# A fused four-layer kernel: graph keys on column tiles, the MLP's second product in four pieces, and orders of their own for filling and draining

## The chip, the cores and the metric

The kernel runs on one core of one Trainium2 chip. The metric is the device time of one execution in microseconds; the time before is a median of three runs. A core has five engines that run side by side, each with its own list of instructions: TensorE (PE, with the weight loads shown as PEld), VectorE (DVE), ScalarE (ACT), GpSimd (POOL) and SyncE (SP), which here issues the DMA transfers. An engine works through its list in order, so an instruction that waits for a semaphore holds everything behind it.

## The reference

Sixteen batch items (256 tokens by 256 features, fp32) pass through four conditioned layers. Cut to what is computed:

```python
# layer 0: low-rank products with weights made from the condition
y = gelu((x @ a1) @ bb1.T);  x = (y @ a2) @ bb2.T + x
# layer 1: graph attention on the first 20 tokens, two directions
self_feat = concat(x, q) @ W_self.T + b_self            # q: the condition
for d in range(2):
    qh, kh = self_feat @ Wq[d].T, self_feat[:, :20] @ Wk[d].T    # 16 heads of 16
    w = softmax(where(adj_d > 0, qh.kh / 4, NEG) + bias_d)
    output += (w @ self_feat[:, :20]) @ Wout[d] + bout[d]
x = x + relu(self_feat + output)
# layer 2: a transformer block, modulated by the condition
x = x + g_msa * (attention(modulate(ln(x))) @ Wo + bo)
x = x + g_mlp * (gelu(modulate(ln(x)) @ W1 + b1) @ W2 + b2)
# layer 3: linear attention
q, k = softmax(q, features), softmax(k, tokens)
x = x + gate * (silu(modulate(ln(q @ (k.T @ v)))) @ out_W + out_b)
```

## The kernel before

All weights stay in SBUF (`W`, 128 partitions), loaded at the start. An item is handled in three parts, and three items are in work at once. Part F ("first") is layer 0, the graph layer and the start of layer 2, up to its queries and keys. Part A is the rest of layer 2: the split of queries and keys into bf16 parts, their way through DRAM into `stack`, the softmax maxima (`m0` to `m7`), the exponentials (`e0` to `e7`), the value products (`p0` to `p3`), the output product and the MLP. Part L is layer 3. Part N loads the next item's input.

A phase is one pass over an order list. `run` unrolls eighteen phases: one with N alone, one with F alone (item 0), one with A of item 0 and F of item 1 (called the second phase here), fourteen steady ones with A, L and F of three neighbouring items, one with A and L (the last but one), one with L alone (the last). The stretch of the first phases before item 0's first matmul is the setup, which makes the low-rank weights and loads data.

The order within a phase is written out by hand in `ORDER`, one list for each engine, used in every phase. An entry as `F:gk` is the stage `gk` of part F. Entries of a part that the phase lacks are skipped. Some letters have a rule: `M` (the modulation parameters of all items, computed once) runs only in the phase with F alone; `K` entries are fillers, matmuls of the identity whose result nobody reads, which run only where F or L is alone; `BUSY` says how many there are at each (4 or 8). Fillers `A:d0` to `A:d4`, four matmuls each, run with every part A. Waits are counters: each stage waits for the named steps of other engines and raises its own.

The steps that matter here:

- `F:gk` on TensorE (`gat_keys`): the graph keys of the 20 tokens, weights stationary, 20 columns moving: 8 products (16 records in the profile, as each fp32 product has two). VectorE (`gat_keys`, lines 1206 and 1210) adds the bias (`kb`) and spreads them into `kbd`.
- `F:gv` (`gat_vals`): `sf`, the 20 tokens padded to 32, stationary; 128 columns of the output weights moving; four products side by side on output partitions 0, 32, 64 and 96. VectorE spreads them into `vbd` (line 1216).
- `F:s0`, `F:s1`: graph scores of the two token tiles; on VectorE the mask, bias, maximum and subtraction (lines 1231 to 1238); on ScalarE the exponential (L955); `F:r0`, `F:r1`: sum, reciprocal on VectorE and the normalisation of `PR` on POOL (L548); `F:t0`, `F:t1`: turns of `PR` (L732); `F:pv`: the product with `vbd`.
- `G:adj`: six VectorE instructions on the adjacency (from L1167).
- `A:w2a`, `A:w2b`: the MLP's second product, two output tiles, eight fp32 products (16 records) each; `A:h0` to `A:h3` the first product, with the Gelu on ScalarE (L1026).
- `L:lq`, `lk`, `lv`, `lkt`, `lqt`, `lc`, `ly`, `n3b`, `lo`: the linear layer's queries, keys, values, two turns, context, output, its norm and last product, all through one bank `LB`, so each waits until the one before is read.
- `POOL`: `F:parf` copies the modulation parameters of the item and, for item 0, waits for all of `M:mod`; it stands ahead of `G:r0`.

## Time and profile before

| | us |
|---|---|
| median of three runs | 1284.17 (1282.99 to 1285.06) |
| the profiled execution | 1290.57 |
| its span, first to last instruction | 1288.8 |
| TensorE busy | 1179.6 (92%) |
| VectorE busy | 868.6 (67%) |
| ScalarE busy | 549.9 (43%) |
| POOL busy | 112.7 (9%) |
| mean granted TensorE clock | 0.979 |

The profiled execution is one of its own; the medians are compared with each other. "Granted clock" is TensorE's clock as a share of its full 2.4 GHz; its other level is 0.5 (1.2 GHz). A phase is best told by the time at which its `A:v`, the first product of part A, starts: 95.38 for the second phase, 167.86 for the first steady one, 602.47 for the one in the middle whose rows are shown below, 1181.96 for the last but one. Part A ends at 1248.06.

### The profile page before, as it was taken

To read this page: it belongs to the slowest core of one execution; us is meant where nothing else is said; L and a number is where in the kernel's file an instruction comes from. 1 tells how busy PE (TensorE), PEld (TensorE's weight loads), DVE (VectorE), ACT (ScalarE), POOL (GpSimd) and SP (SyncE) were. 2 spreads that over 40 slices of the span, in tenths; PEclk is the share of its full clock that TensorE was granted. 3 is DMA by queue.
4 is the path that set the end of the run, shared out by engine and by line. 5 is a ranking of instruction groups with operands and counts; after the bars stand their busy time and mean duration, and the time that the engine had idled before them with its cause. 6 is when DMAs were issued, how large, how long until landed. Compare 5 with 4: busy or idle time off the path is not lost.

```text
span 1288.8 us, 20150 instructions
## 1 busy us (share of the span) xinstructions
PE 1179.6 (92%) x8054; PEld 909.0 (71%) x8054; DVE 868.6 (67%) x1744; ACT 549.9 (43%) x916; POOL 112.7 (9%) x213
## 2 busy tenths in 40 slices
PE   5868899999999999999999999999999999998888
PEld 2655677767786777767786777767787777777576
DVE  2546578595958688595958688595958688694532
ACT  1022526345353526355353526355353526354342
POOL 1010102020010202020010202020010202010010
PEclk9978999999999999999999999999999999999898
DMA  9503030302203030302113030402114030502000
GB/s 378 213 6 87 5 83 2 96 10 69 37 31 75 1 105 2 96 10 68 38 31 75 1 105 2 96 10 67 39 31 75 1 105 2 96 2 59 24 9 9
DMA packets 49074, 72.49 MB, mean 56 GB/s; under 512 B 8259, under 2 KB 37587, under 8 KB 48083
## 3 DMA queue, kind: packets, MB, share of 16 engines
q1 hardware_dynamic: 48980, 71.21, 20.5%
q8 instruction: 63, 1.03, 0.3%
q14 instruction: 31, 0.25, 0.1%
HBM read 54.12 MB, written 16.79 MB: 55 GB/s over the span
## 4 chain that ended last, share of the span: by engine, by line
PE 62%; DVE 23%; ACT 7%; POOL 3%; issue 2%; DMA 2%; SPq 1%; DVEq 0%; POOLq 0%; ACTq 0%
PE SS L562 18%; PE FB L562 15%; PE VB L562 14%; PE LB L562 8%; DVE mx_ L1314 6%; DVE x_ L1277 2%; DMA W<-in_low 2%; POOL PR L548 2%; PE FB L732 2%; PE LB L588 1%; ACT L1054 1%; ACT probs L1010 1%; DVE xn_l L1272 1%; PE SS L588 1%; DVE S L1234 1%
## 5 line engine op out<-in xcount | busy, mean ns | idle before, releaser
L1010 ACT ACTIVATE probs<-SS 128x1024 f32<-128x1024 f32 x128 | 124.5, 1030 | 191.4 <-PE SS L562 191.4
L562 PE MATMUL SS<-stack 98*128 98x256 bf16 (+1 forms) x1024 | 149.5, 279 | 19.7 <-DVE mx_ L1314 8.2
L1314 DVE TENSOR_REDUCE mx_<-SS 128x4 f32<-128x1024 f32 x128 | 147.9, 1210 | 3.6 <-PE SS L562 3.6
L562 PEld LDWEIGHTS SS<-stack 98*128 98x128 bf16 (+1 forms) x1024 | 91.8, 99 | 67.2 <-ACT probs L1010 20.5
L562 PE MATMUL SS<-xm_a,W 128*128 128x256 f32 x512 | 117.4, 382 | 1.1 <-ACT xm_a L973 1.1
L562 PE MATMUL VB<-big_a,W 128*128 128x256 f32 x512 | 115.6, 379 | 0.0
L562 PEld LDWEIGHTS SS<-xm_a,W 128*128 128x128 f32 x512 | 94.7, 190 | 18.7 <-issue 5.8
L562 PEld LDWEIGHTS VB<-big_a,W 128*128 128x128 f32 x512 | 96.1, 190 | 12.4
L548 POOL TENSOR_TENSOR PR<-PR,ri_f 128x640 f32<-128x640 f32 x32 | 40.6, 1269 | 701.2 <-DVE ri_f L1245 700.1
L1286 DVE TENSOR_SCALAR big_f<-FB,V 128x256 f32<-128x256 f32 x64 | 27.9, 479 | 104.1 <-PE FB L562 104.1
L562 PE MATMUL FB<-graph,W 128*128 128x256 f32 (+1 forms) x512 | 90.8, 321 | 1.0 <-DVE graph L1191 1.0
L562 PEld LDWEIGHTS FB<-graph,W 128*128 128x128 f32 x512 | 77.3, 192 | 8.3 <-DVE graph L1191 1.4
L562 PE MATMUL VB<-probs,vp 128*32 128x256 f32 x1024 | 65.4, 384 | 0.5 <-ACT probs L1010 0.5
L562 PE MATMUL LB<-W,xm_l 128*128 128x256 f32 x256 | 62.5, 388 | 1.6 <-ACT xm_l L973 1.1
L562 PE MATMUL FB<-xm_f,W 128*128 128x256 f32 x256 | 58.5, 382 | 0.4 <-ACT xm_f L973 0.4
L732 PE MATMUL FB<-ident,PR 128*128 128x128 f32 x256 | 35.5, 284 | 23.7 <-POOL PR L548 23.7
L1026 ACT ACTIVATE big_a<-SS,V 128x256 f32<-128x256 f32 x128 | 50.1, 478 | 11.8 <-PE SS L562 11.6
L562 PEld LDWEIGHTS FB<-xm_f,W 128*128 128x128 f32 x256 | 49.0, 192 | 7.5 <-issue 0.9
L562 PEld LDWEIGHTS LB<-W,xm_l 128*128 128x128 f32 x256 | 48.3, 195 | 8.4 <-ACT xm_l L973 1.3
L562 PE MATMUL VB<-ident 128*128 128x256 bf16 x320 | 51.0, 284 | 0.3 <-DVE vp L1308 0.3
L955 ACT ACTIVATE PR<-S 128x640 f32<-128x640 f32 x32 | 23.6, 738 | 63.8 <-DVE S L1238 63.8
L732 PEld LDWEIGHTS FB<-ident,PR 128*128 128x128 f32 x256 | 30.0, 146 | 28.5 <-POOL PR L548 26.9
(226 smaller groups left out, 2156.3 us busy)
## 6 DMA issues: line engine op xcount, KB each, us to landing
stack<-scr SPq DMA_DIRECT2D x256, 64.0 KB, 3.1
scr<-part SPq DMA_DIRECT2D x96, 128.0 KB, 1.9
stack<-scr SPq DMA_DIRECT2D x64, 128.0 KB, 3.2
graph<-in_adj SPq DMA_DIRECT2D x16, 440.0 KB, 3.5
W<-in_low SPq DMA_DIRECT2D x2, 2048.0 KB, 19.4
x<-in_x SPq DMA_DIRECT2D x16, 256.0 KB, 2.7
W<-in_w SPq DMA_DIRECT2D x1, 4096.0 KB, 16.6
out_x<-lout SPq DMA_DIRECT2D x16, 256.0 KB, 2.1
```

Of the source, the lines that this page charges most:

```text
L548: pool.tensor_tensor(PR[:, t, :, 0:M], PR[:, t, :, 0:M], ri_f[:, t, :].unsqueeze(2).to_broadcast([P, 2 * H, M]), ALU.mult)\
L562: return pe.matmul(out_, lhsT, rhs, start=start, stop=stop)
L588: last = pe.transpose(bank[:, c * T + t * P:c * T + (t + 1) * P], src[:, t, c * P:(c + 1) * P], ident[:, :])
L732: last = pe.transpose(FB[:, g // 4, g % 4 * P:(g % 4 + 1) * P], PR[:, t, 4 * g:4 * g + 4, :].rearrange("p h m -> p (h m)"), ident[:, :])
L955: act.activation(PR[:, t, :, 0:M], S[:, t, :, :], ACT.Exp).then_inc(*act_gat.inc(f"e{t}"))
L1010: act.activation(probs[:, u % 4, :, :].rearrange("p a t -> p (a t)"), SS[:, u % 2, :], ACT.Exp)\
L1026: last = act.activation(hid[:, m, :], AB[(i + 2) % 4][:, k * T:(k + 1) * T], ACT.Gelu, bias=vec("mb1")[:, m:m + 1])
L1054: "exp": lambda it, s: act.preload_act_table_set("natural_log_exp_and_others"),
L1234: dve.tensor_tensor(scores, scores, heads(bias), ALU.add).then_inc(*dve_gat.inc(f"a{t}"))
L1277: last = dve.scalar_tensor_tensor(out=dst[:, c, :], in0=bank[:, c * T:(c + 1) * T], scalar=gate[:, c:c + 1], in1=base[:, c, :], op0=ALU.mu ...
L1286: last = dve.tensor_scalar(qk[:, k, c, :], FB[:, k, c * T:(c + 1) * T], vec(b)[:, c:c + 1], 1.0 / DH if k == 0 else 1.0, ALU.add, ALU.mult)
L1314: dve.tensor_reduce(mx2[:, :, 2 * u:2 * u + 2].rearrange("p t k -> p k t"), SS[:, u % 2, :].rearrange("p (k t n) -> p k t n", k=2, t=TT), ...
```

## The change

- **Keys.** `gk` becomes a product like `gv`: `sf` stationary (32 rows), 128 columns of the key weights moving, four side by side. Both are one TensorE stage now, `F:gk`, with 32 records. The keys come out with tokens on partitions, so ScalarE copies them to a new tile `kt` (`gat_copy_keys`, 128x128) and TensorE turns them in a new stage `F:gkt`, which waits for the copy and for `vbd`. VectorE reads the turned keys for `kb`; the order of its steps becomes values, second query, keys. `gat_scores` of tile 0 waits for `kbd` and the second query instead of `vbd`.
- **Second product.** `w2a` and `w2b` are cut into halves of four k-tiles, `w2a0 w2a1 w2b0 w2b1`; `w2a0` needs `h0` and `h1` only.
- **Orders.** `BEGIN` is used for the first three phases, `ORDER` for the fourteen steady ones, `END` for the last two. The steady lists have no `K` entries any more; in `BEGIN` and `END` they stand at other places. `BUSY` is unchanged, and so are the five steps `d0` to `d4`, whose places move.
- **Table loads.** `T:exp` and `T:gelu` replace `A:exp` and `A:gelu` and run in phases without part A too. `END` has one pair, `BEGIN` and `ORDER` two.
- **POOL and SP.** `G:r0` and `G:r1` stand ahead of `F:parf`; `G:r1` ahead of `A:xb2`; `L:parl` first. The adjacency load stands ahead of the store.

```diff
 ORDER = {
     "PE": '''
-        F:low1 A:v K:b_low2 F:low2 K:b_n2 L:n2 K:b_low3 F:low3 K:b_low4 A:d0 F:low4 K:b_n2b A:d1 L:n2b F:sum K:b_self
-        F:self K:b_lq L:lq K:b_gq0 F:gq0 M:mod A:m0 A:m1 F:gk M:modT A:m2 A:d2 A:m3 A:d3 A:m4 A:d4 A:x0 A:m5 A:m6
-        F:gq1 A:m7 K:b_lk L:lk A:x1 A:e0 A:e1 K:b_gv F:gv A:e2 A:e3 A:p0 A:e4 A:e5 A:p1 K:b_s0 F:s0 A:e6 A:e7 K:b_lv
-        L:lv A:p2 A:p3 K:b_lkt L:lkt A:ot K:b_s1 F:s1 A:yt K:b_lqt L:lqt A:wo K:b_t0 F:t0 A:n1 K:b_lc L:lc K:b_t1 F:t1
-        K:b_ly L:ly A:n1b K:b_pv F:pv A:h0 A:h1 K:b_n3b L:n3b K:b_n0 F:n0 A:h2 A:h3 K:b_lo L:lo K:b_n0b F:n0b A:w2a
-        K:b_q F:q F:k A:w2b
+        F:low1 A:v F:low2 L:n2 A:d0 F:low3 F:low4 L:n2b A:d1 F:sum L:lq F:self A:m0 A:m1 F:gq0 A:m2 A:d2 A:m3 A:d3
+        F:gk A:m4 A:d4 A:x0 A:m5 A:m6 F:gq1 A:m7 L:lk A:x1 A:e0 F:gkt A:e1 A:e2 A:e3 F:s0 A:p0 A:e4 A:e5 A:p1 A:e6
+        L:lv A:e7 A:p2 A:p3 L:lkt A:ot F:s1 A:yt L:lqt A:wo F:t0 A:n1 L:lc F:t1 L:ly A:n1b F:pv A:h0 A:h1 F:n0 A:h2
+        A:h3 F:n0b L:n3b A:w2a0 F:q F:k L:lo A:w2a1 A:w2b0 A:w2b1
     "DVE": '''
-        A:cq A:rk F:low1 A:v A:ck L:n2 F:low3 L:n2b F:low4 F:sum F:self L:lq F:gq0 A:m0 A:m1 A:m2 A:m3 A:m4 A:x0 A:m5
-        A:m6 A:m7 F:gk A:x1 L:lk F:gq1 F:gv G:adj F:s0 L:lv F:r0 L:ls A:ot F:s1 M:mod A:wo F:r1 A:n1 L:lc A:n1b L:ly L:n3b
-        F:pv F:n0 L:tanh F:n0b F:q L:lo F:rq F:k A:w2b
+        A:cq A:rk F:low1 A:v A:ck L:n2 F:low3 L:n2b F:low4 F:sum L:lq F:self A:m0 A:m1 F:gq0 A:m2 A:m3 A:m4 A:x0 A:m5
+        A:m6 A:m7 F:gv F:gq1 A:x1 F:gk L:lk G:adj F:s0 L:lv L:ls F:r0 A:ot F:s1 A:wo F:r1 A:n1 L:lc A:n1b L:ly L:n3b
+        F:pv F:n0 F:n0b L:tanh L:lo F:q F:rq F:k A:w2b
     "ACT": '''
-        A:rk F:low2 A:exp L:n2 L:n2b L:lq A:e0 A:e1 A:e2 A:e3 L:lk A:e4 A:p1 A:e5 A:e6 A:e7 M:mod F:s0 A:p3 L:lkt A:yt F:s1
-        L:lqt F:t0 A:n1 F:t1 A:n1b L:ly A:gelu A:h0 L:n3b L:tanh A:exp F:n0 A:gelu A:h1 A:h2 A:h3 F:n0b F:q F:rq F:k
+        A:rk F:low2 T:exp L:n2 L:n2b L:lq F:gk A:e0 A:e1 A:e2 A:e3 L:lk A:e4 A:p1 A:e5 A:e6 A:e7 F:s0 A:p3 L:lkt A:yt
+        L:lqt F:s1 F:t0 A:n1 F:t1 A:n1b L:ly T:gelu A:h0 A:h1 T:exp F:n0 F:n0b T:gelu A:h2 L:n3b L:tanh A:h3 F:q F:rq
+        F:k
     "POOL": '''
-        F:low F:parq F:parf G:r0 A:para A:xb1 L:parl A:xb2 G:r1 L:xb3
+        L:parl F:low F:parq A:para A:xb1 G:r0 G:r1 F:parf L:xb3 A:xb2
     "SP": '''
-        A:stack A:neg0 N:x A:neg1 L:store N:adj
+        A:stack A:neg0 N:x A:neg1 N:adj L:store
+BEGIN = {
+    "PE": '''
+        K:b_low2 F:low1 A:v F:low2 F:low3 A:d0 F:low4 A:d1 K:b_n2 F:sum F:self K:b_low3 F:gq0 A:m0 A:m1 A:m2 A:d2 A:m3
+        A:d3 A:m4 K:b_low4 A:d4 A:x0 A:m5 A:m6 F:gk A:m7 F:gq1 A:x1 F:gkt A:e0 A:e1 A:e2 F:s0 K:b_n2b K:b_self A:e3
+        A:p0 K:b_lq K:b_gq0 A:e4 A:e5 K:b_lk A:p1 M:mod A:e6 A:e7 K:b_gv F:s1 K:b_s0 K:b_lv A:p2 A:p3 A:ot F:t0
+        K:b_lkt K:b_s1 K:b_lqt K:b_t0 M:modT A:yt A:wo F:t1 A:n1 K:b_lc K:b_t1 F:pv A:n1b K:b_ly K:b_pv F:n0 K:b_n3b
+        A:h0 A:h1 K:b_n0 K:b_lo K:b_n0b A:h2 F:n0b A:h3 A:w2a0 F:q F:k K:b_q A:w2a1 A:w2b0 A:w2b1
+    "DVE": '''
+        A:cq A:rk F:low1 A:v A:ck F:low3 F:low4 F:sum F:self F:gq0 A:m0 A:m1 A:m2 A:m3 A:m4 A:x0 A:m5 A:m6 A:m7 F:gv
+        F:gq1 F:gk A:x1 G:adj F:s0 F:r0 F:s1 A:ot F:r1 A:wo A:n1 M:mod A:n1b F:pv F:n0 F:n0b F:q F:rq F:k A:w2b
+    "ACT": '''
+        A:rk T:gelu F:low2 F:gk T:exp A:e0 A:e1 A:e2 A:e3 A:e4 A:p1 A:e5 A:e6 F:s0 A:e7 A:p3 F:s1 M:mod A:yt F:t0 F:t1
+        A:n1 A:n1b F:n0 T:gelu A:h0 A:h1 A:h2 F:n0b A:h3 F:q F:rq F:k
+    "POOL": '''
+        A:para A:xb1 F:low F:parq G:r0 G:r1 F:parf A:xb2
+    "SP": '''
+        A:stack A:neg0 A:neg1 N:x N:adj
+END = {
+    "PE": '''
+        A:v K:b_low2 L:n2 K:b_n2 K:b_low3 K:b_low4 K:b_n2b L:n2b K:b_self K:b_lq L:lq A:d0 A:d1 A:m0 A:m1 A:m2 A:d2
+        A:m3 A:d3 A:m4 A:d4 K:b_gq0 A:x0 A:m5 A:m6 A:m7 L:lk A:x1 K:b_lk K:b_gv K:b_s0 A:e0 A:e1 A:e2 A:e3 A:p0 A:e4
+        A:e5 A:p1 K:b_lv A:e6 A:e7 A:p2 A:p3 A:ot L:lv A:yt A:wo L:lkt K:b_lkt A:n1 L:lqt K:b_s1 L:lc A:n1b K:b_lqt
+        L:ly A:h0 A:h1 K:b_t0 K:b_lc K:b_t1 K:b_ly K:b_pv L:n3b K:b_n3b K:b_n0 K:b_lo K:b_n0b A:h2 A:h3 A:w2a0 A:w2a1
+        L:lo A:w2b0 A:w2b1 K:b_q
+    "DVE": '''
+        A:cq A:rk A:v A:ck L:n2 L:n2b L:lq A:m0 A:m1 A:m2 A:m3 A:m4 A:x0 A:m5 A:m6 A:m7 A:x1 L:lk A:ot L:lv L:ls A:wo
+        A:n1 A:n1b L:lc L:ly L:n3b L:tanh L:lo A:w2b
+    "ACT": '''
+        A:rk T:exp L:n2 L:n2b L:lq A:e0 A:e1 A:e2 A:e3 A:e4 A:p1 A:e5 A:e6 A:e7 L:lk A:p3 A:yt L:lkt L:lqt A:n1 A:n1b
+        L:ly T:gelu A:h0 A:h1 A:h2 A:h3 L:n3b L:tanh
+    "POOL": '''
+        L:parl L:xb3 A:para A:xb1 A:xb2
+    "SP": '''
+        A:stack A:neg0 A:neg1 L:store
...
             alone = first if a is None and lin is None else None
-            parts = {"A": a, "L": lin, "F": first, "G": first, "N": following, "M": alone,
+            parts = {"A": a, "L": lin, "F": first, "G": first, "N": following, "M": alone, "T": a or lin or first,
...
             def gat_keys(it, s):
-                wk = w("gk", 2 * C)
-                for d in range(2):
-                    for m in range(C):
-                        for c in range(C):
-                            last = mm(FB[:, 0, (d * C + m) * M:(d * C + m + 1) * M],
-                                      wk[:, d * C + c, m * P:(m + 1) * P], sf[:, c, 0:M], c == 0, c == C - 1)
-                last.then_inc(*pe_gat.inc("k"))
+
+                for name, at in (("gv", 0), ("gk", P)):
+                    for c in range(C):
+                        for a in range(4):
+                            last = mm(FB[a * MP:(a + 1) * MP, 0, at:at + P], sf[:, c, 0:MP],
+                                      w(name, C)[:, c, a * P:(a + 1) * P], c == 0, c == C - 1)
+                last.then_inc(*pe_gat.inc("kv"))
+
+            def gat_turn_keys(it, s):
+                pe.wait_ge(*act_gat.at(s, it, "kt"))
+                pe.wait_ge(*dve_gat.at(s, it, "vbd"))
+                pe.transpose(FB[:, 0, 0:P], kt[:, :], ident[:, :]).then_inc(*pe_gat.inc("k"))
...
             def gat_scores(it, s, t):
-                pe.wait_ge(*dve_gat.at(s, it, "vbd" if t == 0 else "m0"))
+                pe.wait_ge(*dve_gat.at(s, it, "kbd" if t == 0 else "m0"))
+                pe.wait_ge(*dve_gat.at(s, it, "q1"))
...
-            def mlp_down(it, s, m):
+            def mlp_down(it, s, m, i):
+
                 K = MLP // P
-                for k in range(K):
+                for k in range(i * K // 2, (i + 1) * K // 2):
                     if m == 0 and k % 2 == 0:
                         pe.wait_ge(*act_mlp.at(s, it, f"h{k // 2}"))
...
+            def gat_copy_keys(it, s):
+                act.wait_ge(*pe_gat.at(s, it, "kv"))
+                act.activation(kt[:, :], FB[:, 0, P:2 * P], ACT.Copy).then_inc(*act_gat.inc("kt"))
```

## Rows read from the trace of the kernel before

**Rows 1.** Stretches of the span (us from its start): busy time of each engine, granted clock, DMA

```profile
core 0: us, PE busy (x) PEld busy (x) DVE busy (x) ACT busy (x) POOL busy (x), PEclk, DMA share, GB/s
31.64:95.38 63.74, 48.21 (x333) 35.13 (x333) 28.94 (x67) 11.97 (x16) 3.42 (x9) 0.87 0.28 112
95.38:167.86 72.48, 62.91 (x414) 46.41 (x410) 42.80 (x77) 28.33 (x41) 5.51 (x10) 0.93 0.20 47
602.47:674.90 72.43, 69.06 (x479) 53.90 (x479) 53.41 (x108) 33.29 (x56) 6.64 (x12) 1.00 0.18 47
1181.96:1248.06 66.10, 53.33 (x322) 39.58 (x323) 28.60 (x57) 27.16 (x45) 4.31 (x6) 0.90 0.14 37
1248.06:1288.80 40.74, 32.16 (x212) 26.18 (x210) 12.35 (x32) 10.35 (x19) 1.04 (x1) 0.87 0.02 7
```

**Rows 2.** Chain that ended last, first item: start, length, engine, tile, line

```profile
42.59 1.31 PE SS L562 x12
...
54.14 1.06 DVE cond_ L1167
...
66.72 0.19 DVE par_all L1117
...
69.30 0.19 POOL par_f L515
69.49 1.24 POOL PR L548
...
83.78 1.28 ACT L968
```

**Rows 3.** Timeline of TensorE, first item: start, length, line, operation

```profile
45.56 1.92 PE L562 MATMUL VB<-probs,sil 128*32 128x512 f32 x16
...
77.94 2.00 PE L562 MATMUL FB<-big_f,vbd 128*64 128x256 f32 x16
```

**Rows 4.** The same chain, last two phases

```profile
1215.63 1.73 PE LB L562 x8
...
1251.29 1.28 ACT L968
...
1282.26 3.13 PE LB L562 x8
```

**Rows 5.** A stretch of the last phase, columns as in rows 1

```profile
1279.00:1281.00 2.00, 2.00 (x12) 1.50 (x11) 0.00 (x0) 1.17 (x3) 0.00 (x0) 0.50 0.00 0
```

**Rows 6.** Timeline of TensorE, one steady phase; in brackets the idle time before

```profile
616.28 1.86 PE L562 MATMUL FB<-graph,W 128*128 128x20 f32 x16
...
628.05 0.64 PE L562 MATMUL FB<-W,graph 128*32 128x128 f32 x16
...
648.98 1.09 PE L732 MATMUL FB<-ident,PR 128*128 128x128 f32 x8 [0.91 <-POOL PR L548]
...
653.25 3.72 PE L562 MATMUL SS<-xm_a,W 128*128 128x256 f32 x16
...
674.90 0.48 PE L562 MATMUL VB<-W,xm_f 128*128 128x256 f32 x1 [0.28 <-DVE x_ L1277]
```

**Rows 7.** Timeline of TensorE, second phase

```profile
108.05 1.05 PE L562 MATMUL SS<-stack 96*128 96x256 bf16 x8 [0.85 <-DMA stack<-scr]
...
142.91 1.09 PE L732 MATMUL FB<-ident,PR 128*128 128x128 f32 x8 [1.80 <-POOL PR L548]
```

**Rows 8.** Timeline of ScalarE, the same steady phase

```profile
607.05 0.29 ACT L966 ACTIVATE rstd_l<-mv_l,eps_c 128x2 f32<-128x2 f32 x1
...
639.77 0.60 ACT L1043 ACTIVATE kT<-LB 128x512 f32<-128x512 f32 x1
```

**Rows 9.** Chain that ended last, the same steady phase

```profile
634.63 0.83 DVE S L1231
...
647.66 1.27 POOL PR L548
```

More of the change, by code:

```diff
@@ L380, in run @@
             phase(order, stages, (last, 0), (last - 1, 1), (last, 1), None)
-            phase(order, stages, (last, 1), (last, 0), None, None)
-            phase(order, stages, None, (last, 1), None, None)
+            phase(end, stages, (last, 1), (last, 0), None, None)
+            phase(end, stages, None, (last, 1), None, None)
         @block.sync
@@ L550, in gat_norm @@
                     .then_inc(*pool_g.inc(f"p{t}"))
-            run(pool, ORDER["POOL"], {
+            run(pool, "POOL", {
                 "low": low, "xb1": shift_1, "xb2": shift_2, "xb3": shift_3, **each("r", gat_norm, TT),
```

60 lines of the change are left out of this document (34 added, 26 removed).

## Prediction

> **What bounds the kernel now.** I read the stretches first [rows 1]. Fourteen steady phases fill the time from 167.86 to 1181.96: 1014.1 us, 72.44 each. In one of them TensorE is busy 69.06 of 72.43 us at full clock, VectorE 53.41, ScalarE 33.29. So TensorE sets the steady time, and only its work or its short stalls can be taken out. The other stretches are different. The first item alone takes 63.74 us with TensorE busy 48.21 (much of that fillers) and a granted clock of 0.87. The second phase takes 72.48 us though it has no third-layer part, with TensorE at 62.91. The last two take 66.10 and 40.74 us, with clocks of 0.90 and 0.87. These four, 243 us, are chains of waits, not work, and there an order can give much.
>
> The chain of waits of the first item comes next [rows 2]: VectorE starts on the adjacency at 54.14; from there the chain runs through scores, exponentials, then the sixteen small modulation instructions of `M:mod` (from 66.72) to the POOL copy `par_f` at 69.30, and only then POOL normalises `PR` at 69.49. On TensorE `pv` starts at 77.94 [rows 3]. In the last phase the chain has two ScalarE table loads of 1.28 us each, alike, at 1251.29 and 25 us later, blocks of twelve fillers (1.31 at full clock [rows 2]), and a product at half speed, 3.13 us for eight matmuls [rows 4]; the clock there is 0.50 [rows 5], the 1.2 GHz level.
>
> In a steady phase [rows 6], the reader is to see that TensorE waits 0.91 for POOL at the second turn, that the key product takes 1.86 us for sixteen records only 20 columns wide, and that from the MLP's first product (653.25) to the next phase's start (674.90) nothing but 0.28 is idle.
>
> **First item.** Four pieces add up.
> (a) Fillers no longer stand between the early steps: twelve sat before the second-layer projection (a 1.31 block at 42.59 [rows 2] stands before the first query, like those before it). Their input is ready some 0.3 to 0.8 earlier each. I take 1.0.
> (b) From the first query to the adjacency: `M:mod` (1.92 [rows 3]) and its turn leave this place, another 1.31 block shrinks to four fillers, the keys lose about 0.6 (below), and the values' separate product (0.64, as in the steady row [rows 6]) goes. Against it come the turn of the keys, 0.2, and VectorE's query and key steps, 1.8, that now stand right before the adjacency. Adding up the new steps, the adjacency begins at 49.9 instead of 54.14, 1.0 of it being (a): 3.2 for (b).
> (c) Adjacency start to the end of the second scores is 12.6 us (54.14 to 66.72), unchanged: 62.5. Then exponential, sum and reciprocal, 1.9, and POOL's 1.27, end at 65.8, as neither the modulations nor `par_f` stand before them. The second turn starts at 65.8, and `pv` after one filler block at 68.1, instead of 77.94: 9.8 in all, so 5.6 from (c). The modulations now go behind, in VectorE's idle time before `pv`.
> (d) Behind `pv`, the table load at 83.78 [rows 2] goes, as Ln and Exp then share the set that `T:exp` loads: 1.3. With 1.3 less idle time I expect TensorE to keep its full clock for the turn back and the first query product, 1.2 more.
> Sum 12.3; I take 12.
>
> **Second phase.** The keys move behind the row maxima, so these follow each other sooner (1.0); the second POOL normalisation, for which TensorE waits 1.80 [rows 7], now stands ahead of the shift `xb2` (1.04) and of VectorE's gate step (0.9), and the MLP's input no longer waits behind `pv` and its half-clock stretch (1.5 to 2). The start, where TensorE waits 0.85 for the gather of the stack [rows 7], stays: it hangs on the same splits. Together 3.5.
>
> **Steady phases.** The new key and value product: 32 records, each of 32 output rows and 128 columns, four side by side. The present values' product has 16 such records in 0.64 [rows 6]; so 1.25. If they did not overlap, each would cost what a 20-column record costs, 1.86/16 = 0.116, so 3.7: the upper bound. I take 1.25, since it is the same form. Turn of the keys 0.2. Away go 1.86 and 0.64, so TensorE does about 1.0 us less (at the bound, 1.4 more). ScalarE's new copy of 128x128 lies between 0.29 and 0.60 [rows 8]; I take 0.3; it is covered, ScalarE being idle there until the exponentials. The four pieces of the second product have the same 32 matmuls: 0 in work.
> But TensorE's 1.0 lies where it marches in step with VectorE: from the query softmax to the last gate VectorE has work almost without a gap. Its own work does not change. It gains as the linear layer's query softmax (2.1 us) starts 1.3 earlier, `self` (0.8) coming behind it; it loses as `d1` moves behind `n2b` (0.3 later for `sum`) and as the first maxima now stand before the first query, where they meet the gather: about 0.7 less than before is between the start of the phase and what the gather allows. Step by step I get the first graph scores (634.63 [rows 9]) 0.2 earlier, the attention's turn 0.3, the second normalisation (647.66) 0.35 to 0.4 earlier. Behind it the list is without stalls today, so the gain stays, unless the new tail takes it: `lo` now wants the tanh, which stands behind a table load, `h2` and `n3b` on ScalarE, and I find it 0.1 to 0.2 late. Net 0.25 a phase, 3.5 for fourteen. Bounds: 0.8 a phase if the gather lands early (11), a loss of 0.4 if it or `lo` is later than I think (-6).
>
> **Last but one.** `L:lv` (1.73 [rows 4]) leaves the place before the last two value products, and the linear layer's exponentials move behind `e7`; part of both is hidden by ScalarE. I take 1.2 at the gate step. At the front the fillers `d0 d1` move to just before `m0`, at half clock costing up to 0.5 there. The table loads between `h0` and `h1` go, hidden today by the other product. Net 1.
>
> **Last phase.** The two table loads on the chain, 2.6 [rows 4]. Four fillers instead of twelve before `n2` (0.25, the rest being covered by the gate step). Blocks between `lv` and `ly` (twelve fillers each, 1.31 as in [rows 2]) are now placed behind the product that frees the next engine: 1.5 over three; one larger block before `lv` gains only the half-clock part. And the idle time before `n2b` falls from 2.3 to 1.0, before `n3b` from 3.2 to 0.3. If the clock then stays up, the two stretches at 0.50 [rows 5] go: `lo` alone 1.4, turns and fillers 2.0. Sum 7.8; I take 7.
> ScalarE: Activation LUTs, section on what ACT_TABLE_LOAD costs, in the Trainium skill, gives a switch 1283 ns plus a drain of about 1380; by it the two loads would be worth 5.3, so the last phase 9.7. In the trace the next activation follows a load after 0.01 to 0.02, which speaks for 1.28.
>
> **The sum.** 12 + 3.5 + 3.5 + 1 + 7 = 27. The profiled execution took 1290.57 (span 1288.8 and 1.8 around it), 6.4 above the median 1284.17. 1290.6 - 27 = 1263.6, by the ratio of the two 1257.3: I say 1257.
>
> **Rivals.**
> 1. *The clock does not stay up.* Fewer fillers between early steps leave short gaps; the first item's steps from the projection to the second query could run at half rate (four steps of 1.7 longer by half to all of that, 4 us), and the last phase's stretches stay at 0.50 (3.4), the second phase 2. Gain 27 - 9 = 18: 1266. For it: rows 5 show half clock after gaps of 2 to 3 us. Against: gaps shrink. TensorE: Matmul & The Clock Gate, in the Trainium skill, part on the clock gate, says that the slow state is the default and sustained activity lifts it, which is this rival's reason. Chance 0.17.
> 2. *The steady gain is larger*: the second turn is reached 0.8 earlier, as the gather lands sooner with the adjacency load moved away from it. 27 + 8 = 35: 1249. Against: ScalarE's chain of eight exponentials with two copies between leaves little. Chance 0.13.
> 3. *The steady phases lose a little*, `lo` or `m0` stalling the list by 0.5 net: 7 lost instead of 3.5 won, 1267. Chance 0.10.
> 4. *Slower than before*: `m0` and `m1` stand before the query product, and TensorE is in order. If the gather's landing holds them, all behind waits too, and VectorE as well. It decides from 23.5/14 = 1.7 us a phase; at 2.2, 31 us lost against 23.5 won, 1291. The gather is 20 transfers issued one behind the other, ready by my count within 0.5 to 1 of the new `m0`; 1.7 is beyond that. Chance 0.03.
> 5. *No effect*: the first item bound elsewhere (weights landing late), its 12 and the rest offset by rival 3. 1283. Chance 0.02.
> The forecast has 0.55.
>
> **Numbers.** Faster is all but rivals 4 and 5: 0.95; same 0.02, slower 0.03; 0.2%, 2.6 us, is about what a measurement of this kernel tells from none. The range takes in rivals 1 to 3: 1244 to 1272; the bound of 3.7 for the keys is held by VectorE's pace and falls inside it.
>
> **What would show it.** `pv` of the first item near 68; the phase step near 72.2; the key and value product 1.25 over 32 records, and a wait before the second turn below 0.9; `m0` waiting for the gather; no load between Ln and Exp in the last phase, and that phase near 33 us. Wrong if the clock in the first item is near 0.5 behind 36 us, or if `m0` waits over 1 us in each phase.

## The result, and the profile after

| | before | after |
|---|---|---|
| median of the runs, us | 1284.29 (1282.99 to 1285.06) | 1273.46 (1271.43 to 1275.49) |
| the profiled execution, us | 1290.57 | 1273.01 |
| its span, us | 1288.8 | 1271.3 |

The ratio of the times is 0.9912, 95% interval [0.9898, 0.9927]: 10.8 us less, where 27 were forecast. The direction was right; the time lies 1.5 us above the stated range, and well under half of the gain came.

The head of the page of the kernel after:

```profile
span 1271.3 us, 20256 instructions
...
PE 1152.5 (91%) x8070; PEld 881.6 (69%) x8070; DVE 871.9 (69%) x1744; ACT 550.5 (43%) x926; POOL 123.1 (10%) x213
```

TensorE does 27 us less than before. The stretches of the kernel after, cut at the same events as [rows 1] (the last border lies 0.1 us ahead of its event); the third is one steady phase:

```profile
core 0: us, PE busy (x) PEld busy (x) DVE busy (x) ACT busy (x) POOL busy (x), PEclk, DMA share, GB/s
29.98:84.90 54.92, 46.52 (x330) 33.54 (x330) 29.79 (x67) 10.74 (x16) 4.55 (x10) 0.88 0.35 140
84.90:153.94 69.04, 57.58 (x415) 42.42 (x411) 42.63 (x77) 26.27 (x40) 4.41 (x9) 1.00 0.19 50
590.43:662.97 72.54, 67.96 (x480) 52.53 (x480) 53.54 (x108) 33.83 (x57) 7.38 (x12) 1.00 0.18 47
1171.29:1237.40 66.11, 52.26 (x321) 39.13 (x322) 29.46 (x57) 24.87 (x43) 4.23 (x5) 0.92 0.15 38
1237.40:1271.30 33.90, 28.51 (x213) 23.39 (x211) 12.35 (x32) 7.79 (x17) 1.04 (x1) 1.00 0.02 9
```

The span adds up from them (a phase starts at its value product, the first matmul into `VB` from `xm_f`):

| stretch, us | before | after | gained | forecast |
|---|---|---|---|---|
| setup | 31.64 | 29.98 | 1.7 | 0 |
| first item | 63.74 | 54.92 | 8.8 | 12 |
| second phase | 72.48 | 69.04 | 3.4 | 3.5 |
| fourteen steady phases | 1014.1 | 1017.35 | -3.3 | 3.5 |
| last but one | 66.10 | 66.11 | 0 | 1 |
| last | 40.74 | 33.90 | 6.8 | 7 |

The 1.7 us of the setup are scatter: over all profiles of this study it ends between 29.98 and 31.77, with either kernel's lists.

In a steady phase TensorE's work fell by 1.1 us (69.06 [rows 1] to 67.96) and the phase did not get shorter. TensorE's timeline of that phase answers to [rows 6]:

```profile
590.43 1.99 PE L612 MATMUL VB<-W,xm_f 128*128 128x256 f32 x8 [0.28 <-DVE x_ L1331]
...
607.09 1.08 PE L612 MATMUL FB<-W,graph 128*32 128x128 f32 x32
...
615.04 0.27 PE L761 MATMUL FB<-ident,kt 128*128 128x128 f32 x1
...
636.64 1.09 PE L780 MATMUL FB<-ident,PR 128*128 128x128 f32 x8 [0.91 <-POOL PR L598]
640.92 3.72 PE L612 MATMUL SS<-xm_a,W 128*128 128x256 f32 x16
...
662.97 1.35 PE L612 MATMUL VB<-W,xm_f 128*128 128x256 f32 x5 [0.28 <-DVE x_ L1331]
```

Keys and values together take 1.08 and the turn 0.27, against 1.86 for the keys and 0.64 for the values before. The second turn stands 46.21 us behind the start, before 648.98 - 602.47 = 46.51: 0.30 won. From it to the next start it is 26.33 now and was 25.92: 0.41 lost.

The first item, TensorE's timeline, answers to [rows 3] (`pv` was at 77.94):

```profile
67.39 1.09 PE L780 MATMUL FB<-ident,PR 128*128 128x128 f32 x8 [1.45 <-POOL PR L598]
...
69.73 2.00 PE L612 MATMUL FB<-big_f,vbd 128*64 128x256 f32 x16
```

The last phase, ScalarE's timeline, answers to the loads of [rows 4]; between the Ln (L1019) and the Exp (L1021) no table load stands any more:

```profile
1240.40 0.29 ACT L1019 ACTIVATE rstd_l<-mv_l,eps_c 128x2 f32<-128x2 f32 x1 [7.83 <-DVE mv_l L1320]
1240.73 0.20 ACT L1021 ACTIVATE rstd_l<-rstd_l 128x2 f32<-128x2 f32 x1
```

### The profile page after: what moved, and what is told of

The parts are those of the page before. It is cut to its first block, busy times and chain, and to the rows that moved or that the text cites. A ratio compares the mean times of both kernels' runs of the same rounds, so it can differ in the third digit from the quotient of the medians.

```text
span 1271.3 us, 20256 instructions
## 1 busy us (share of the span) xinstructions
PE 1152.5 (91%) x8070; PEld 881.6 (69%) x8070; DVE 871.9 (69%) x1744; ACT 550.5 (43%) x926; POOL 123.1 (10%) x213
## 4 chain that ended last, share of the span: by engine, by line
PE 48%; DVE 30%; issue 11%; POOL 3%; ACT 3%; SPq 2%; DMA 1%; DVEq 0%; POOLq 0%; ACTq 0%
PE VB L612 13%; PE SS L612 12%; PE FB L612 12%; PE LB L612 6%; DVE mx_ L1368 6%; POOL PR L598 3%; SPq L478 2%; DVE bias L1224 1%; DVE cond_ L1220 1%; DMA stack<-scr 1%; PE FB L780 1%; PE LB L638 1%; DVE x_ L1331 1%; DVE graph L1221 1%; DVE S L1288 1%
## 5 line engine op out<-in xcount | busy, mean ns | idle before, releaser
L1455 DVE SCALAR_TENSOR_TENSOR sil_l<-sil_l,xm_l 128x512 f32<-128x512 f32 x16 | 11.1, 692 | 87.7 <-ACT sil_l L1104 87.7
L612 PE MATMUL VB<-probs,vp 128*32 128x256 f32 x1024 | 68.5, 385 | 1.9 <-ACT probs L1063 0.2
L612 PE MATMUL FB<-graph,W 128*128 128x256 f32 x256 | 62.0, 385 | 3.4 <-DVE graph L1244 3.0
L1079 ACT ACTIVATE big_a<-SS,V 128x256 f32<-128x256 f32 x128 | 53.3, 469 | 23.7 <-PE SS L612 23.5
L612 PEld LDWEIGHTS FB<-graph,W 128*128 128x128 f32 x256 | 46.0, 190 | 12.5 <-DVE graph L1244 7.1
L1004 ACT ACTIVATE kt<-FB 128x128 f32<-128x128 f32 x16 | 4.4, 277 | 101.6 <-PE FB L612 101.6
L612 PE MATMUL VB<-ident 128*128 128x256 bf16 x320 | 48.3, 274 | 0.0
L612 PEld LDWEIGHTS VB<-probs,vp 128*32 128x32 f32 x1024 | 26.7, 109 | 30.1 <-ACT probs L1063 12.5
```

Source lines behind the costliest of these rows:

```text
L612: return pe.matmul(out_, lhsT, rhs, start=start, stop=stop)
L1079: last = act.activation(hid[:, m, :], AB[(i + 2) % 4][:, k * T:(k + 1) * T], ACT.Gelu, bias=vec("mb1")[:, m:m + 1])
```

## The experiments

Fifteen further runs followed. A "step" is the distance of two steady value products in the profiled execution. Apart from single longer phases it repeats to 0.01 us within one, so it tells more than the whole time, which scatters by 4 to 10 us between executions. Each ratio is to the kernel before, timed beside that run (medians 1285.1 to 1286.9 us). A run without a ratio was executed once.

**The kernel before, profiled once more.**

> The kernel before, unchanged, profiled once more. Its profiled execution took 1290.57 us where the median of its timed runs is 1284.3. Theory: that execution had some 6 us that a usual one has not, and they lie ahead of the second phase (setup at half clock, low-rank weights landing late): this time the execution takes about 1284, the second phase starts near 89 to 91 us instead of 95.4, and everything behind it is as before (steady step 72.44, last two phases 66.1 and 40.7). Rival: the execution was usual, the second phase starts at 95.4 again and the 6 us are what a profile costs: about 1290.

1286.62 us, span 1284.9: neither outcome. The second phase started at 94.44 and not at 89 to 91, so the excess did not lie ahead of it. The steps are 72.44 again (one of 74.11, with the gather late), but the second phase took 69.96 and the last two together 104.4, where the first profile had 72.48 and 106.84. TensorE's clock in the second phase was 0.98 (0.93 in the first profile) and the same 414 matmuls took 59.96 us (62.91). So 2.5 us of the second phase, and 2.4 of the last two, lay in stretches of half clock that not every execution has. The two later kernels with the old filling and draining lists, `e9_adj_late_before` and `e13_queries_act_before`, show the same scatter: second phase 72.82 and 69.89, last phase 38.1 and 39.3.

**The new steady order, taken back piece by piece.** `e1_tail` takes back the last third of the lists (VectorE's too), `e2_head` the first third; `e3_steady_old` has all five steady lists as before, and of the change the new keys, the four pieces and the lists for filling and draining.

```diff
 e1_tail, ORDER["PE"]
-... A:h0 A:h1 F:n0 A:h2 A:h3 F:n0b L:n3b A:w2a0 F:q F:k L:lo A:w2a1 A:w2b0 A:w2b1
+... A:h0 A:h1 L:n3b F:n0 A:h2 A:h3 L:lo F:n0b A:w2a0 A:w2a1 F:q F:k A:w2b0 A:w2b1
 e1_tail, ORDER["ACT"]
-... A:h0 A:h1 T:exp F:n0 F:n0b T:gelu A:h2 L:n3b L:tanh A:h3 F:q F:rq F:k
+... A:h0 L:n3b L:tanh T:exp F:n0 T:gelu A:h1 A:h2 A:h3 F:n0b F:q F:rq F:k
 e2_head, ORDER["PE"]  (DVE likewise)
-F:low1 A:v F:low2 L:n2 A:d0 F:low3 F:low4 L:n2b A:d1 F:sum L:lq F:self A:m0 A:m1 F:gq0 A:m2 ...
+F:low1 A:v F:low2 L:n2 F:low3 A:d0 F:low4 A:d1 L:n2b F:sum F:self L:lq F:gq0 A:m0 A:m1 A:m2 ...
```

> The changed kernel with the tail of the steady lists as before: on TensorE n3b before n0, lo before n0b, both output tiles' halves w2a0 w2a1 and w2b0 w2b1 together; on ScalarE n3b and tanh before the second load; on VectorE tanh before n0b and q before lo. Theory: the new tail costs 0.4 us a steady phase (from the second turn to the next phase's start 26.3 instead of 25.9), because lo waits for the tanh behind a table load and because one more change of matmul stream costs 0.1; undone, the steady step falls from 72.53 to about 72.15 and the time by 5 to 6 us, to 1268 (ratio to the kernel before 0.987). Rival: the tail is not at fault, as what it loses is slack in front of the MLP's gate step: step 72.5, time 1273.

> The changed kernel with the head of the steady lists as before: d1 ahead of n2b, self ahead of lq, first query ahead of m0 and m1. Theory: the new head gains 0.3 us a phase up to the second turn but makes the first maxima meet the gather of the stack (1.8 and 0.2 us of waiting in two phases of the profile); undone, the step is 72.8 in all fourteen phases, none is longer, and the time goes up by 1 to 3 us, to 1275. Rival: the head gains nothing, the gather's late landings in some phases outweigh it: the time falls to about 1271.

> The changed kernel, its filling and draining lists kept, with the steady lists of before on all five engines; only the new keys stay (keys and values as one product at the place of the old keys, the turn of the keys at the place of the old values). It tells what the keys alone are worth in a steady phase. Theory: VectorE sets the pace where the keys stand, so TensorE's 1.0 us less per phase is not seen: step 72.3 to 72.5, time 1271 to 1273, ratio 0.990. Rival: the keys' 1.0 us shows, step 71.4 to 71.8, time 1261.

`e1_tail`: 1269.08 us, ratio 0.987 [0.9838, 0.9902], step 72.13: the new tail costs 0.40 a phase. `e2_head`: 1292.72 us, 1.006 [1.0036, 1.0084], step 73.52 and from the eighth phase on 75.08: both outcomes missed. With the rest of the new order in place the head is worth 1.0 a phase, not 0.3: VectorE's first query stands ahead of the first maximum again, and no key product fills TensorE's time until that maximum is done, so TensorE waits:

```profile
608.63 0.61 PE L612 MATMUL SS<-stack 96*128 96x256 bf16 x4 [1.42 <-DVE mx_ L1368]
```

`e3_steady_old`: 1270.96 us, 0.9891 [0.987, 0.9913], step 72.48. This last is the number to explain: with the old order the new keys take 1 us of work off TensorE (68.08 busy) and give nothing. Part of the answer stands in TensorE's timeline. The product at the place of the keys is 0.78 us shorter (1.08 for 1.86), and behind it, where the kernel before had no wait, TensorE now waits for a maximum:

```profile
749.79 0.61 PE L612 MATMUL SS<-stack 96*128 96x256 bf16 x4 [0.54 <-DVE mx_ L1368]
```

**Where the fillers stand in the first item.**

```diff
 e4_front_fill, BEGIN["PE"]
-K:b_low2 F:low1 A:v F:low2 F:low3 A:d0 F:low4 A:d1 K:b_n2 F:sum F:self K:b_low3 F:gq0 ... A:m4 K:b_low4 A:d4
+F:low1 A:v K:b_low2 F:low2 K:b_n2 K:b_low3 F:low3 A:d0 K:b_low4 F:low4 A:d1 F:sum F:self F:gq0 ... A:m4 A:d4
```

> The changed kernel, with only the PE list of the first item's lists altered: the fillers stand again between the steps of the low-rank product and right behind the value product (where the kernel before had them), and the other stages keep their new order. Theory one: the 9.0 us that the first item gained between the third step of the low-rank chain and the value product of the second item come from the order of the real stages, and the fillers only sit in idle time; then the stretch from the first low-rank step to that product stays at 54.9 to 55.5 us, the kernel at 1272 to 1275 us. Rival: where the fillers stand sets the granted clock in the first 20 us of the item (it was 0.50 from about 30 to 41 us after the start), and moving them moves the stretch by 1.5 to 4 us, in either direction; the kernel at 1269 to 1278 us.

1271.77 us, 0.9888 [0.9865, 0.9912], no different from the change. The stretch of the first item took 52.34 us, less than the 54.9 to 55.5 of theory one. The rival can't be told from scatter: the clock from 30 to 42 us differs between executions of the same lists too. This stretch is 54.92 in the profile of after and 54.88 in `e1_tail` (clock 0.57 in both), 51.16 in `e5_last_no_T` and 51.17 in `e7_split_gather` (1.00), all with the same lists for it. The granted clock (third column from the end) of the kernel after:

```profile
30.00:34.00 4.00, 2.78 (x18) 1.01 (x22) 0.85 (x2) 0.60 (x1) 0.05 (x1) 0.55 1.08 400
34.00:38.00 4.00, 3.45 (x19) 1.55 (x19) 1.11 (x2) 0.00 (x0) 0.00 (x0) 0.50 1.09 463
38.00:42.00 4.00, 4.00 (x15) 3.29 (x14) 0.88 (x2) 0.00 (x0) 0.00 (x0) 0.67 1.01 434
```

and of `e5_last_no_T` in the same windows:

```profile
30.00:34.00 4.00, 2.35 (x22) 0.82 (x22) 1.08 (x3) 0.60 (x1) 0.18 (x2) 1.00 1.06 388
34.00:38.00 4.00, 3.75 (x22) 3.01 (x23) 1.76 (x4) 0.00 (x0) 0.00 (x0) 1.00 1.07 455
38.00:42.00 4.00, 3.47 (x23) 2.48 (x25) 1.27 (x3) 0.00 (x0) 0.00 (x0) 1.00 1.04 451
```

With the clock at 2.4 GHz the order of the first item is worth 63.74 - 51.17 = 12.6 us; in the profile of after it stood at 1.2 GHz for some ten of them and gave 3.7 back. From the product of keys and values on, the two timelines agree: 39.34 us to the end of the stretch in both.

**The table loads of the last phase.**

```diff
-"T": a or lin or first,
+"T": a or first,
```

> The changed kernel, in which only the last phase (the linear half of the last item alone) no longer loads ScalarE's tables ahead of the stage that needs them, so that each load stands again right ahead of its first activation. The last phase took 33.90 us after the change, 40.74 before. Theory one: the early loads remove two loads of 1.28 us from the path and the remaining 4 us come from the clock, which the fillers at the new places keep at 1.00; then the last phase becomes 36.3 to 36.7 us and the kernel 2.6 us slower, about 1276 us. Rival one: the gaps that the loads open let the granted clock fall again, and the last phase goes back to 39 to 41 us, 1279 us. Rival two: the loads are hidden behind other work of the phase, and the phase stays at 33.9 us.

1275.63 us, 0.9923 [0.9893, 0.9952]. The last phase took 36.5 us against 33.9, at clock 1.00 in both: 2.6 for the two loads, as theory one said. ScalarE's timeline of it:

```profile
1237.18 0.29 ACT L1019 ACTIVATE rstd_l<-mv_l,eps_c 128x2 f32<-128x2 f32 x1 [7.83 <-DVE mv_l L1320]
1237.50 1.28 ACT L1021 ACT_TABLE_LOAD   x1
1238.79 0.20 ACT L1021 ACTIVATE rstd_l<-rstd_l 128x2 f32<-128x2 f32 x1
```

The Exp starts 0.01 us behind the load. By the Trainium skill, ScalarE: Activation LUTs, section "What ACT_TABLE_LOAD costs", each would have cost 1.38 us more. The measured 2.6 for two loads decides against that.

**Does TensorE's work count there at all?** The new product issued twice:

```diff
+                for name, at in (("gv", 0), ("gk", P)):      # once more, same result
+                    ...
                 for name, at in (("gv", 0), ("gk", P)):
```

> The changed kernel with the new product of keys and values of the graph (`FB`, 128x128, 32 matmuls) issued twice in each phase, the second result over the first with the same numbers: 1.08 us of TensorE work more in each phase, at the place where the change took 1 us away. Theory one: that place lies in the stretch in which VectorE and ScalarE pace the attention, so that TensorE's saving there (and its loss) turns into waiting; the steady step stays at 72.4 to 72.6 us and the kernel within 2 us of 1273. Rival: TensorE does pace that stretch and the 1 us that the change saved was lost elsewhere in the phase; then the steady step grows by 0.8 to 1.1 us, to 73.4, and the kernel by 12 to 15 us, to 1287.

1283.59 us, step 73.42: the rival. The doubled product takes 0.87 us more, not 1.08:

```profile
978.22 1.95 PE L612 MATMUL FB<-W,graph 128*32 128x128 f32 x64
```

So 0.87 us more in the new order costs 0.89, while in the old order (`e3_steady_old`) 0.8 us less at the keys' place gave nothing. Both hold at once if in the old order something else ends just behind TensorE. It also means that in the new order TensorE's list does set this stretch. What the new order would take with the old keys was not run.

**The long phases.**

```diff
 e7_split_gather: e1_tail, and the key side of the gathers from GpSimd
-                        if j % 2 == 0:
-                            gather(i, 1, j, 2, rows_of(i, 1, 0, 2))
 ... POOL: F:parq A:stack G:r0 ...
+                    pool.dma_start(stack[...], src).then_inc(stacked_k[i], 16)
```

> The kernel of the run e1_tail (the changed kernel with the old order of the last third of the steady lists, whose steady step was 72.13 us in most phases and 72.3 to 75.1 in six of them), and beside it half of the gathers into `stack` (the key side, 4 of 10 transfers of each half) are issued from GpSimd's queue and not from SyncE's; SyncE keeps the other six. Theory one: the longer phases are those in which the first attention product waits for the gather into `stack` (1.05 to 1.80 us in e1_tail), and two queues land it earlier; then all phases take 72.1 us, and the kernel about 1263 us, 6 us less than e1_tail. Rival one: the landing does not depend on the queue but on when the keys and queries leave ScalarE and VectorE; the waits and the time stay as in e1_tail, 1269 us. Rival two: GpSimd's slower issue makes the landing later, and the wait for `stack` appears in every phase: 1 us and more in each, 1285 us.

1268.3 us, 0.986 [0.9836, 0.9883], no different from `e1_tail`. TensorE's waits for the gather, total, times and longest, `e1_tail` first and then this one:

```profile
PE SS L612 <- DMA stack<-scr: 9.2, 11, 1.8
```

```profile
PE SS L629 <- DMA stack<-scr: 6.9, 10, 1.5
```

So the queue is not what makes a transfer into `stack` land late now and then. The longer phases cost `e1_tail` 6.8 us in all, this run 2.9, before nothing in one profile and 1.9 in the other, and after 1.31 and 0.59. Of after's two, the first is the gather (TensorE waits 1.8), the second the small transfer of the negated maxima `nmx`, behind the first exponential:

```profile
1055.65 1.05 PE L612 MATMUL SS<-stack 98*128 98x256 bf16 x8 [0.52 <-DMA stack<-nmx]
```

**Is it VectorE's queue?** In a steady phase after, VectorE works without a gap from the first maximum to the first graph scores `S`. So its six adjacency instructions, 3.9 us, went to an idle place near the end of the phase before:

```diff
 ORDER["DVE"]
-... F:gk L:lk G:adj F:s0 ... F:n0 F:n0b L:tanh ...
+... F:gk L:lk F:s0 ... F:n0 F:n0b B:adj L:tanh ...     # B: the following item
```

> The changed kernel, in which VectorE's six operations on the adjacency of an item (`cond_`, `adjw`, `bias`, `mask`, 3.9 us in a row) no longer stand in the middle of the phase, right ahead of the first scores of the graph (`S`), but near the end of the phase before, behind the normalisation `xn_f`, where VectorE had been idle for 5.6 us. Theory one: from the maxima on VectorE works without a gap up to `S`, and waits there for nothing but its own queue, so that it, not TensorE, sets that stretch; the 1 us that the new keys take off TensorE is hidden behind it. Then the steady step falls from 72.53 to 71.4 to 71.9 us (TensorE's queue and ScalarE's `probs` end last instead), and the kernel to 1258 to 1266 us. Rival one: ScalarE's `probs` (0.9 us of waits in each step) sets the stretch; the step stays at 72.4 to 72.5 us. Rival two: the 3.9 us in the tail delay the first LayerNorm-to-query evictions, and the step grows.

> The kernel before the change, with only the same move of the six adjacency operations on VectorE (and the adjacency's load ahead of the store on SyncE, which that needs). In the trace of before, the product of the first scores ends on TensorE within 0.02 us of the end of VectorE's adjacency work: both queues end together. Theory one (VectorE and TensorE tie there): relieving VectorE alone gives little, the steady step stays at 72.1 to 72.45 us, the kernel at 1280 to 1287 us. Rival: VectorE alone sets the step; then it falls as in e8_adj_late, to 71.9 us or less, the kernel to 1276 us or less.

> The run e3_steady_old (the new keys and the new first and last phases with the steady lists of before, step 72.48 us) with the same move of the adjacency operations. With e3_steady_old, before and e9_adj_late_before it makes a square of old and new keys, adjacency in the middle and late. Theory one: only with both is the time of the new keys given out: the step falls by 0.6 to 1.0 us, to 71.5 to 71.9 us. Rival: the step stays within 0.2 us of 72.48, as something other than VectorE's queue stands behind TensorE.

Steps 72.53, 72.44 and 72.45: not one moved. (Whole times 1274.74, ratio 0.991 [0.9878, 0.9943]; 1287.34; 1272.16.) VectorE now idles ahead of `S`, here in `e10_adj_late_old_lists`, and nobody gains:

```profile
763.45 0.83 DVE L1264 TENSOR_TENSOR graph<-kb,blk 128x640 f32<-128x640 f32 x1
767.97 0.82 DVE L1286 TENSOR_TENSOR S<-FB,mask 128x640 f32<-128x640 f32 x1 [3.70 <-PE FB L613]
```

That theory fell. A gap-free queue was not the bound; what it did *earlier* in the gap-free stretch is the next candidate.

> What the runs point to, put together: the changed kernel with the old order of the last third of the steady lists (e1_tail), the key side of the gathers on GpSimd's queue (e7_split_gather, 72.13 us a step, 1268.3 us), and the adjacency operations late on VectorE. If the three add up, the step is 71.1 to 71.6 us and the kernel 1253 to 1262 us; if the stretch behind the scores takes the gain of the adjacency back, it stays at 72.1 us and 1266 to 1269 us.

1268.62 us, 0.9863 [0.9841, 0.9884], step 72.13, the second of its two outcomes. Its second phase took 73.83 us, where `e7_split_gather` had 69.58: TensorE waits 2.21 for the gather there (1.22 in `e7_split_gather`) and the score products behind it run at half speed, eight in 1.89. `e14_best2` below has the same (73.75); why the gather is later there stays open.

**Is it the maxima?** There are eight maxima (1.15 each, VectorE). Each frees the room for the score product two behind it, and by the program the product for ScalarE's first exponential `probs` waits for the seventh. VectorE's eviction of the first graph query stands right ahead of the first maximum in the old order, and between the second and the third in the new one. So both evictions went to ScalarE, which idles there:

```diff
-                    last = dve.tensor_scalar(q[:, m, :], FB[:, 1, m * T:(m + 1) * T], vec("gbq")[:, k:k + 1],
-                                             float(DH) ** -0.5, ALU.add, ALU.mult)
+                    last = act.activation(q[:, m, :], FB[:, 1, m * T:(m + 1) * T], ACT.Identity,
+                                          bias=vec("gbq")[:, k:k + 1], scale=float(DH) ** -0.5)
```

(`gbq` is scaled once at the start; `F:gq0` and `F:gq1` leave VectorE's lists and enter ScalarE's around the copy of the keys.)

> The run e3_steady_old (new keys, steady lists of before, step 72.48 us), in which the two evictions of the graph's queries (`gq`, `gq1`, 0.87 us each) are ScalarE's and no longer VectorE's; the bias is scaled once at the start. In e3_steady_old the first maximum `mx_` waits on VectorE for the first of them, the eight maxima then run without a gap (9.2 us), and ScalarE's first `probs` starts 25.3 us after the value product in the kernel before and after alike. Theory one: the eight maxima on VectorE set the start of `probs`, and TensorE's 1.1 us are hidden behind them; then the first maximum starts up to 0.7 us earlier, and the step falls by 0.4 to 0.8 us, to 71.7 to 72.1 us, the kernel to 1260 to 1266 us. Rival one: another chain sets the start of `probs` (the gather of `stack`, or the eight exponentials themselves): the step stays at 72.4 to 72.5 us. Rival two: ScalarE's evictions take longer than VectorE's and come late for the second query product; the step grows.

> The kernel before with the same move of the two query evictions to ScalarE. With before, e3_steady_old and e12_queries_act it makes a square of keys and evictions. Theory one (maxima on VectorE hide TensorE's saving): with the old keys, 1.73 us of key product stand on TensorE between the second and the third maximum, and TensorE had waited only 0.5 us for the maxima in all, so that the step falls by 0 to 0.5 us here, less than in e12_queries_act: 72.0 to 72.45 us. Rival: the step falls as much as in e12_queries_act, and TensorE has no part in it.

> The run e11_best (72.13 us a step, 1268.6 us) with the two query evictions on ScalarE. Its head has the first two maxima ahead of the first query, and TensorE had waited 0.2 us in all for maxima. If what VectorE gives up (0.87 us between the second and the third maximum) is worth something there, the step is 71.5 to 72.0 us and the kernel 1260 to 1266 us; if TensorE's own queue is then the bound (the product of keys and values stands between the fourth and fifth score product), the step stays at 72.1 us.

`e12_queries_act`: 1260.34 us (1257.48 to 1262.43), ratio 0.9811 [0.9792, 0.983], step 71.78, the best kernel of this study. `e13_queries_act_before`: step 72.09, 1282.99 us. `e14_best2`: step 72.13, 1268.0 us, 0.987 [0.9853, 0.9886], the second of its two outcomes: with the new head, taking 0.87 us off VectorE ahead of the third maximum moves nothing. VectorE now waits there for TensorE's score products:

```profile
750.68 2.36 DVE L1392 TENSOR_REDUCE mx_<-SS 128x4 f32<-128x1024 f32 x2 [0.26 <-PE SS L630]
753.55 1.23 DVE L1392 TENSOR_REDUCE mx_<-SS 128x4 f32<-128x1024 f32 x1 [0.51 <-PE SS L630]
```

So the answer depends on the order. In the old one VectorE's queue up to the fifth maximum holds the first exponential back; in the new one TensorE's own list does, from the first query to the fifth score product, as `e6_kv_twice` says too. The square of steps, all in the old order:

| | queries on VectorE | queries on ScalarE |
|---|---|---|
| old keys | 72.44 (before) | 72.09 (`e13`) |
| new keys, old steady lists | 72.48 (`e3`) | 71.78 (`e12`) |

The new keys are worth 0.31 us a step, but only when VectorE has one query less ahead of its maxima; and that move is worth 0.35 with the old keys and 0.70 with the new ones. The maxima on VectorE and the first exponential on ScalarE, in one steady phase of each. Before (phase start 747.33):

```profile
761.60 5.74 DVE L1314 TENSOR_REDUCE mx_<-SS 128x4 f32<-128x1024 f32 x5
768.03 3.46 DVE L1314 TENSOR_REDUCE mx_<-SS 128x4 f32<-128x1024 f32 x3
...
772.59 1.02 ACT L1010 ACTIVATE probs<-SS 128x1024 f32<-128x1024 f32 x1 [11.04 <-PE SS L562]
```

`e13_queries_act_before` (start 742.30), where the old key product between second and third maximum now makes VectorE wait:

```profile
755.89 2.36 DVE L1321 TENSOR_REDUCE mx_<-SS 128x4 f32<-128x1024 f32 x2
758.47 3.49 DVE L1321 TENSOR_REDUCE mx_<-SS 128x4 f32<-128x1024 f32 x3 [0.22 <-PE SS L563]
...
767.21 1.02 ACT L1023 ACTIVATE probs<-SS 128x1024 f32<-128x1024 f32 x1 [1.98 <-PE SS L563]
```

`e12_queries_act` (start 726.84), where it does not:

```profile
740.42 5.75 DVE L1373 TENSOR_REDUCE mx_<-SS 128x4 f32<-128x1024 f32 x5
746.86 3.46 DVE L1373 TENSOR_REDUCE mx_<-SS 128x4 f32<-128x1024 f32 x3
...
751.43 1.02 ACT L1073 ACTIVATE probs<-SS 128x1024 f32<-128x1024 f32 x1 [1.99 <-PE SS L612]
```

`e6_kv_twice` (start 961.56), where the product, now behind the fourth score product, holds VectorE up:

```profile
977.45 2.35 DVE L1373 TENSOR_REDUCE mx_<-SS 128x4 f32<-128x1024 f32 x2
980.75 1.23 DVE L1373 TENSOR_REDUCE mx_<-SS 128x4 f32<-128x1024 f32 x1 [0.96 <-PE SS L612]
...
987.24 1.02 ACT L1068 ACTIVATE probs<-SS 128x1024 f32<-128x1024 f32 x1 [6.72 <-PE SS L612]
```

One event tells the step of an ordinary phase. First exponential behind the start, and what remains to the next start:

| run | first `probs` | step | rest |
|---|---|---|---|
| before | 25.26 | 72.43 | 47.17 |
| `e13_queries_act_before` | 24.91 | 72.09 | 47.18 |
| `e12_queries_act` | 24.59 | 71.78 | 47.19 |
| `e3_steady_old` | 25.26 | 72.48 | 47.22 |
| `e10_adj_late_old_lists` | 25.27 | 72.45 | 47.18 |
| `e1_tail` | 24.81 | 72.13 | 47.32 |
| `e14_best2` | 24.80 | 72.13 | 47.33 |
| after | 24.81 | 72.53 | 47.72 |
| `e6_kv_twice` | 25.68 | 73.42 | 47.74 |
| `e2_head` | 25.79 | 73.52 | 47.73 |

In these kernels, what moves the first exponential moves the step by the same amount. The rest has three levels: old lists 47.17 to 47.22, the new middle 0.14 more, the new tail 0.40 more again. The late `nmx` transfer above is an exception: it comes behind that event and lengthens the rest.

## Why the prediction was off, point by point

About 16 us of the 27 are missing. The steady phases account for 6.8 of them, the way the sum was anchored for 6.7, the first item for 3.2 and the last but one for 1.0; 1.7 came back by the setup's scatter.

**Steady phases: the step that failed.** "Net 0.25 a phase, 3.5 for fourteen" measured -0.09 a phase and -3.3 in all. The first half came near: the second turn is 0.30 earlier (0.35 to 0.4 forecast), namely the first exponential 0.45 earlier by the head and the keys together and 0.14 lost in the middle. The tail is what was mis-sized: "I find it 0.1 to 0.2 late" measured 0.40 to 0.41, as `e1_tail` shows alone. TensorE's timeline splits it into 0.17 by which `lo` comes late behind the tanh and its table load, which is the wait that the forecast priced, and 0.24 that it put at nothing: 0.1 for `lo` itself and about 0.07 each at `n0b` and at `h2` and `h3`, products that take longer at their new places. The other 1.9 us are two phases in which a transfer into `stack` landed late, by 1.31 and 0.59 us; a profile of before had 1.9 too, so they need not be the change's. Rival 3 described the sign, not the size (7 lost, by `lo` or `m0`): it was given 0.10.

"So TensorE sets the steady time" was a premise that holds for one order and not for the other. Its 69.06 of 72.43 us busy is true, yet in the kernel before VectorE's maxima hold back the first exponential (shown by `e3_steady_old` against `e12_queries_act`). It could be read: the chain of waits of the kernel before, in the phase from 747.33, goes through five of them, and only then back to TensorE:

```profile
761.68 5.67 DVE mx_ L1314 x5
```

In the change's own order TensorE's list is the bound again (`e6_kv_twice`, `e14_best2`). By that, the 1.1 us were taken off where they count in this order, and what stands around them used them up. This last is read from the two runs and not shown: a run of the new order with the old keys would tell. That the forecast was as low as 0.25, with 1.0 us off TensorE, is due to its sentence that this 1.0 "lies where it marches in step with VectorE". The price of the product itself, 1.25 forecast, 1.08 measured, was good, and the bound of 3.7 excluded.

**First item: right mechanism, size open to the clock.** 12 forecast, 8.8 in the profile of after, 12.6 in the two executions with the clock at 2.4 GHz from 30 to 42 us. `pv` was forecast near 68 and came at 69.73; behind the item's start that is 6.6 us earlier than before, and 10.3 in `e5_last_no_T`, against 9.8 forecast. From `pv` to the end of the stretch it is 2.3 less in both (2.5 forecast). The warning sign that the text gave, a clock near 0.5 behind 36 us, is what the profile shows: rival 1, in this stretch alone, at 3.7 us where it said 4. No list decided which level the clock takes there, so whether the 12 came was luck.

**Second phase**: 3.5 forecast, 3.4 measured against one profile of before, 0.9 against the other. The forecast priced half-clock stretches of one execution ("its half-clock stretch (1.5 to 2)") as if the kernel always had them. That 3.4 agrees with 3.5 is therefore in part luck.

**Last but one**: 1 forecast, 0 measured, and 0.8 to 0.9 lost against the second profile of before (65.3). At its front TensorE now waits 3.94 us for VectorE ahead of `n2b` and then runs at half clock for some 7 us, which may be where the gain of the gate step went; no run tested this alone. With the same lists the phase took 64.6 in `e1_tail` and 64.5 in `e2_head`, so this stretch scatters or hangs on what stands ahead of it.

**Last phase**: 7 forecast, 6.8 measured against the first profile of before; the loads are 2.6 of it by `e5_last_no_T`. That the other 4.2 are the clock (0.87 to 1.00, TensorE's matmuls in 28.51 us, before 32.16 [rows 1]) is read from the stretches, not shown by a run with the old fillers. Against the three other executions with the old draining lists (39.1, 38.1, 39.3; clock 0.91 to 0.96) the gain is 4.2 to 5.4, so the agreement with 7 is in part luck too.

**The sum.** 27 were subtracted from the profiled 1290.57 and the result then scaled by 1284.17/1290.57. But the 6.4 us by which that execution lay above the median sat mostly in the filling and draining stretches (4.9 of them, by the comparison with `e0_before_again`), the very ones the change shortens. So they were in part taken off twice. From profile to profile the change gained 17.6, between the medians 10.8. Rival 5 was mis-added: 27 less 12 and less the 10.5 of rival 3 leaves a gain of 4.5, near 1280 and not 1283; nothing hangs on it.

## What to carry to other kernels

Before costing work taken off the busiest engine, follow the chain of waits through that place, and find the one event on which the rest of the phase hangs; here what moved the first exponential moved the step one for one, and 1.0 us less of TensorE's work in the old order, or 3.9 us of VectorE's moved away in either order, moved nothing. Do it again for the new order, since a new order can have another bound: 0.8 us less of key product between the second and third score product gave nothing, and 0.87 us more behind the fourth cost 0.89. Profile the kernel before twice when the change is aimed at filling and draining, since stretches of half clock there come and go by 2 to 4 us, and take the sum from the same execution as its terms or from the medians, not from both.
